# A two-layer recurrent block: norm sums placed a chunk ahead of the scatters, three buffers for gathered rows, the last shared products placed between maxima

## The chip, the cores and the metric

The kernel runs on one core of one Trainium2 chip. The metric is device time in microseconds of one execution; lower is better. PE is the matrix engine (PEld its weight loads), DVE the vector engine, ACT the scalar engine, POOL the GpSimd engine, SP the engine that issues most plain transfers. Each engine works through its own list of instructions in order and waits on semaphores.

## The reference, cut to what matters

Two layers, each `x = x + attention(norm(x)) * silu(feedforward(norm(x)))`, on 4 x 1024 tokens of width 256. The change touches the first layer's norm, its projections and its feed-forward part, which has a shared and a routed half:

```python
xn = _layernorm(x, axis=-1)                       # 4096 tokens, width 256
sb = sigmoid(xn @ gate_w.T) + gate_bias           # 32 experts in 4 groups of 8
# the 2 best groups of each token, then its 8 best experts among their 16
x_lat = xn @ fc1_w.T                              # width 128
h = relu2(jnp.einsum('tl,eil->eti', x_lat, w1)) * cw.T[:, :, None]
y_lat = jnp.einsum('eti,eli->tl', h, w2)
ffn = relu2(xn @ shared_up_w.T) @ shared_down_w.T + y_lat @ fc2_w.T
x = x + lora_attention(xn) * silu(ffn)            # 16 heads of 16
```

## The kernel before

The program has four parts, one after the other: `first_half`, the first attention, the gate network and the second attention. Only `first_half` changes. `first_half_plan` writes out one list of steps, and each engine's function walks through that list and issues its own share of each step, so the list sets the order on every engine. `first_half` has two stages.

**Chunks.** The 4096 tokens are cut into 8 chunks of 512 (c = 0 to 7). For a chunk, PE does twelve heavy steps in the table `heavy`: four `qk` (projection of queries and keys, L111 to L113, six 512-column matmuls each), two `values`, four `shared` (the up product of the shared half) and two `part` (its down product, L649). Between them stand the light steps of the next chunk, by the table `behind`: `sums` (DVE's statistics of the loaded rows, L713 to L718, and POOL's reciprocal root `rs`, L456), `begin` (DVE scales the rows, L723), `turn` (PE transposes them, L610; ACT and DVE split them into `xh` and `xl`), `gate` and `latent` (PE), `gate_turn`, and then on DVE the routing: `groups` (from L784), `chosen`, `eight`, `weigh`, `rank` (to L870). `place` (PE, L635 and L637) turns ranks into positions, `spot` (DVE, L875 to L891) makes indices, and `scatter` (POOL, L465) issues eight indirect transfers that write the chunk's latent rows, each with its 8 expert weights, to `latent_rows` in memory, sorted by group. `load` (SP, L377) brings the rows of `x` in two buffers `xt`. ACT copies each `qk` result to `f_aa`, DVE its low part, and SP stores it (two buffers).

**Slots.** After the last chunk, `count` and `slots` compute 19 slots (`NS`) of 512 rows, each of one group. For a slot POOL issues seven indirect gathers (`gather_slot`): four for the rows (`f_xg`, L483), two for the expert weights (`w_h`, `w_l`, L486) and one for `f_w` (L488); rows and weights have two buffers each. PE transposes the rows (`xturn`, L655), and for each of 8 experts does `up` (L111 to L113, three 512-column matmuls on the split rows `f_xlh`, `f_xll`) and `down` (L682, four 128-column fp32 products, which stand as eight in the trace). ACT does relu and square, DVE weighs and adds up `f_yac` (L953, L956), SP stores it (`y_store`, L440). `xturn` of slot n+1 stands in the list at expert 3 of slot n, `up` runs two experts ahead of `down`. At slots 12 and 13 the step `ahead` lets SP issue the loads of the first two attention units, and in the last four slots every second expert has a `max` (PE L171, DVE L180), the row maxima of the first attention unit. The wait on which the gathers of slot c+2 stand is in POOL's walk:

```python
elif k == "y_store" and c + 2 < NS:
    w.wait_ge(*P.filled(("down", c, GE - 1)))
    w.wait_ge(*P.emptied(("down", c, GE - 1)))
    gather_slot(e, c + 2)
```

`filled` is PE's count of a step, `emptied` the count of the engine that empties its PSUM bank, here DVE. After the slots, `both` and `rows` bring the first maxima to SP, which stores them for the first scores of the attention (PE L1252, ACT's exponential L1202).

Of the kernel before, what the change touches and what calls it, by code (L numbers as in the profile page):

```python
# [222 lines left out]
def first_half_plan():  # L223
# [6 lines left out]
    behind = {0: [("sums",)], 1: [("begin",)], 2: [("turn", 0), ("turn", 1)], 3: [("gate",), ("latent",)],  # L230
              4: [("gate_turn",)], 5: [("groups",)], 6: [("chosen",)], 7: [("eight",)], 8: [("weigh",)],
              9: [("rank",)], 10: [("place",)], 11: [("spot",), ("scatter",)]}
    first = {0: [("chosen", 0)], 1: [("eight", 0), ("w_shared",)], 2: [("weigh", 0)], 3: [("rank", 0)],
             4: [("place", 0), ("w_experts", 0)], 5: [("spot", 0), ("scatter", 0)], 7: [("w_experts", 1)],
             9: [("w_experts", 2)], 10: [("w_experts", 3)]}
    for c in range(NCH):
        if c + 2 < NCH:
            p.append(("load", c + 2))
        for n, x in enumerate(heavy):
            p.append((x[0], c, *x[1:]))  # L240
            if x[0] == "qk":
                p.append(("qk_rest", c, *x[1:]))
            if c == 0:
                p += first.get(n, [])
            if c + 1 < NCH:
                p += [(y[0], c + 1, *y[1:]) for y in behind[n]]
            elif n == 0:
                p += [("count",), ("slots",)]
# [3 lines left out]
    for x, (n, e) in enumerate(ups):  # L252
# [15 lines left out]
def first_half(nc, block, A, M, X):  # L268
    with ExitStack() as ctx:
# [27 lines left out]
        xg = [sb(f"xg{i}", [128, 4, ROW]) for i in range(2)]  # L297
# [31 lines left out]
        for s in plan:  # L329
# [6 lines left out]
            elif s[0] == "xturn":  # L336
                P.take(s, 2)
            elif s[0] in ("w_lora", "turn", "gate", "gate_turn", "latent", "qk", "values", "shared", "part", "place",
# [104 lines left out]
        def pool(e):  # L443
# [7 lines left out]
            for s in plan:  # L451
# [16 lines left out]
                elif k == "slots":  # L468
                    w.wait_ge(slots_set, 1)
                    w.wait_ge(tab_in, 16 * 2 * G)  # L470
                    for i in range(2):
                        w.wait_ge(rows_out[i], 128 * NCH // 2)
                    for n in range(2):
                        gather_slot(e, n)
# [5 lines left out]
        def gather_slot(e, n):  # L480
            at, by = slice(n % 2 * GE, n % 2 * GE + GE), wix[:, n:n + 1]
            for i in range(4):
                e.indirect_dma_start(xg[n % 2][:, i, :], None, X["x_rows"], bass.IndirectOffsetOnAxis(  # L483
                    ap=xix[:, n, i:i + 1], axis=0)).then_inc(xg_in[n % 2], 16)
# [1965 lines left out]
```

## Time and profile before

| | us |
|---|---|
| median of 3 runs | 3354.4 (3350.98 to 3356.95) |
| the profiled execution: its time | 3353.51 |
| the profiled execution: its span | 3351.7 |
| PE busy in the span | 2989.2 (89%) |
| DVE busy | 2083.2 (62%) |
| ACT busy | 1765.9 (53%) |
| POOL busy | 1376.0 (41%) |
| mean granted PE clock, as a share of full | 0.925 |

A row of a timeline has the start in us, the duration in us of the merged instructions, the engine, the line in the program, the operation with its tiles, the count, and in brackets how long the engine stood idle before it and what ended that. The engine names SPq and ACTq are the queues on which an engine issues transfers. "issue" stands where the profile shows nothing that was waited for.

### The profile page before, as it was taken

Reading aid. Unit: us, or ns where it says so; the run is one execution under the profiler, and the core shown is the slowest. Engines: PE = TensorE matmul, PEld = TensorE weight load, DVE = VectorE, ACT = ScalarE, POOL = GpSimd, SP = SyncE. Lnnn points to the kernel's source line nnn. Section 1 sums busy time; section 2 is a strip of 40 time slices with the busy share of each in tenths; the row PEclk is TensorE's granted clock in tenths of the full one; section 3 lists DMA queues with packets and bytes.
Section 4 is the critical chain, followed back from the end, with each engine's and each line's share of the span. In section 5 each row is a group of like instructions: output and inputs, shape, how many; then the busy total and the mean of one; then the engine's idle time right before and its main releaser. Section 6 shows DMA issues by size and latency. Waiting matters only on the chain. (4 is left out here: it accounts for less than half of the span.)

```text
span 3351.7 us, 64520 instructions
## 1 busy us (share of the span) xinstructions
PE 2989.2 (89%) x22748; PEld 2164.9 (65%) x22748; DVE 2083.2 (62%) x5675; ACT 1765.9 (53%) x4505; POOL 1376.0 (41%) x1972
## 2 busy tenths in 40 slices
PE   5777778688888889999979899999999999999999
PEld 4666677653333333444448788878888888878886
DVE  4445445476766768999856555565555655565556
ACT  2222555445555556777734455545555455545553
POOL 0222333322443332000010266657665676657663
PEclk8898989886768778999989999999999999999999
DMA  6422433631211122222032254445544454435442
GB/s 231 157 102 100 133 117 107 152 96 35 63 33 29 31 53 44 40 57 47 8 111 79 77 138 113 114 110 129 118 114 118 116 128 114 113 78 139 113 110 76
DMA packets 389004, 322.03 MB, mean 96 GB/s; under 512 B 218124, under 2 KB 310540, under 8 KB 388684
## 3 DMA queue, kind: packets, MB, share of 16 engines
q1 hardware_dynamic: 371644, 265.15, 32.3%
q0 software_dynamic: 14736, 43.84, 4.3%
q10 hardware_dynamic: 2304, 8.91, 0.7%
q8 instruction: 184, 3.01, 0.4%
q14 instruction: 136, 1.11, 0.1%
HBM read 138.21 MB, written 66.58 MB: 61 GB/s over the span
## 5 line engine op out<-in xcount | busy, mean ns | idle before, releaser
L2078 ACT ACTIVATE b_pp<-b_pp,b_nm 128x192 f32<-128x192 f32 (+2 forms) x1024 | 472.8, 463 | 472.9 <-DVE b_nm L2256 392.2
L1202 ACT ACTIVATE a_pt<-ps 128x512 f32<-128x512 f32 x1024 | 556.0, 594 | 312.2 <-PE ps L1252 274.8
L180 DVE TENSOR_REDUCE mx<-ps 128x2 f32<-128x1024 f32 x512 | 619.2, 1221 | 141.3 <-PE ps L171 107.3
L2048 POOL TENSOR_SCALAR b_pp<-b_pp,b_rc 128x192 f32<-128x192 f32 x960 | 389.4, 428 | 305.6 <-DVE b_rc L2265 305.6
L2277 DVE COPY b_pt<-ps 128x320 f32<-128x320 f32 (+2 forms) x336 | 166.3, 509 | 278.2 <-PE ps L2172 263.3
L1265 PE MATMUL ps<-a_pt,a_v 128*32 128x256 f32 x3072 | 277.9, 447 | 0.0
L2256 DVE CUSTOM_DVE_ANT_0 b_pp<-ps,b_mk 128x192 f32<-128x192 f32 x480 | 170.0, 354 | 124.2 <-PE ps L2150 124.2
L2207 PE MATMUL ps<-b_wo,b_oT 128*128 128x256 f32 x1024 | 241.7, 380 | 4.3 <-ACT b_vv L2071 3.7
L2207 PEld LDWEIGHTS ps<-b_wo,b_oT 128*128 128x128 f32 x1024 | 185.3, 190 | 26.4 <-ACT b_vv L2071 4.4
L956 DVE SCALAR_TENSOR_TENSOR f_yac<-ps,f_xg,f_yac 128x128 f32<-128x128 f32 x532 | 149.3, 344 | 80.3 <-PE ps L682 76.8
L2150 PE MATMUL ps<-b_kp,b_qp 64*128 64x192 f32 x1920 | 189.1, 336 | 9.6 <-DVE b_kp L2231 8.0
L2228 DVE TENSOR_TENSOR b_qf<-ps,xt 128x512 f32<-128x512 f32 x256 | 174.6, 682 | 29.9 <-PE ps L113 28.1
L2078 ACT ACTIVATION_READ_ACCUMULATOR b_pp<-b_pp,b_nm 128x1 f32 x1024 | 191.2, 187 | 0.0
L1185 POOL TENSOR_TENSOR a_s<-a_s,g 128x256 f32<-128x256 f32 x32 | 23.4, 731 | 404.7 <-DVE a_s L1346 404.5
L2150 PEld LDWEIGHTS ps<-b_kp,b_qp 64*128 64x128 f32 x1920 | 153.8, 187 | 47.9 <-issue 47.9
L682 PEld LDWEIGHTS ps<-f_w,f_sq 128*128 128x128 f32 x1216 | 170.4, 204 | 19.4 <-issue 3.9
L2071 ACT ACTIVATE b_vv<-ps 128x256 f32<-128x256 f32 x256 | 97.4, 381 | 159.9 <-PE ps L113 158.5
L2033 POOL TENSOR_TENSOR b_kp<-b_kp,b_rt 128x512 f32<-128x512 f32 x128 | 165.3, 1292 | 35.7 <-DMA b_rt<-b_qf 35.7
L2198 PE MATMUL ps<-b_pt,b_vs 128*64 128x128 f32 x960 | 173.6, 281 | 0.0
L2199 PE MATMUL ps<-b_pt,b_vs 128*64 128x128 f32 x960 | 173.5, 281 | 0.0
L682 PE MATMUL ps<-f_w,f_sq 128*128 128x128 f32 x1216 | 172.7, 288 | 0.8 <-DVE f_yac L956 0.8
L2256 DVE CUSTOM_DVE_ANT_0 b_pp<-ps,b_turned 128x192 f32<-128x192 f32 x480 | 169.5, 353 | 0.0
(351 smaller groups left out, 8048.2 us busy)
## 6 DMA issues: line engine op xcount, KB each, us to landing
b_rt<-b_qf SPq DMA_DIRECT2D x1024, 64.0 KB, 2.0
qk_parts<-f_aa SPq DMA_DIRECT2D x32, 512.0 KB
b_vs<-b_vv SPq DMA_DIRECT2D x120, 128.0 KB, 2.9
b_vb<-b_vv SPq DMA_DIRECT2D x120, 128.0 KB, 3.0
b_vs<-b_vv SPq DMA_DIRECT2D x120, 112.0 KB, 2.8
latent_rows<-f_rows ACTq DMA_DIRECT2D x16, 544.0 KB, 6.0
v_rows<-f_va_ SPq DMA_DIRECT2D x16, 512.0 KB
rl<-in_W1vT SPq DMA_DIRECT2D x32, 256.0 KB, 4.1
```

The costliest lines, as they stand in the source:

```text
L180: e.tensor_reduce(M["mx"][kh % 3][:, :, jt, h], P.pair(s), AX.X, ALU.max, negate=True).then_inc(P.free_sem(s), 1)
L682: m = e.matmul(P.ap(s)[:, i * 128:(i + 1) * 128], sq[d % 4][:, i * 128:(i + 1) * 128], w2[c % 2][:, s[2] * 128:(s[2] + 1) * 128], start=Tr ...
L1202: e.activation(pt[(4 * i + 2 * j + a) % 12][:, :], P.ap((*s, a)), ACT.Exp).then_inc(P.free_sem((*s, a)), 1)
L1265: m = e.matmul(P.ap(group)[32 * j:32 * j + 32, x], vs[b % 2][c][:, 4 * g + j, :], pt[(4 * i + j) % 12][:, x], start=c == half == 0, stop=c ...
L2048: m = e.tensor_scalar(x, x, r[:, 2 * u + h:2 * u + h + 1], 1.0, ALU.mult, ALU.mult)
L2078: e.activation(x, x, ACT.Exp, bias=nm[n % 4][:, c:c + 1], scale=-1.0, accum_out=sm[n % 4][:, c:c + 1]).then_inc(exp_done, 1)
L2150: m = e.matmul(scores(u, h), q[r, d:d + 128], keys, start=True, stop=True)
L2198: e.matmul(o0, vs[x][:, i + u, 0:64], y[:, 0, :], start=u == 0, stop=False)
L2199: e.matmul(o1, vs[x][:, i + u, 64:128], y[:, 1, :], start=u == 0, stop=False)
L2207: m = e.matmul(P.ap(s)[:, 0:256], oT[:, n % 2 * 4 + c, t * 128:(t + 1) * 128], wo[n % 2][:, c, :], start=c == 0, stop=c == 3)
L2228: e.tensor_tensor(qf[x % 2][:, :], P.ap(f), sin[:, t], ALU.mult).then_inc(sin_done, 1)
L2256: m = e.tensor_tensor_reduce(out=weights(n, u, h), in0=scores(u, h), in1=mask, scale=-0.125, scalar=3e38, op0=ALU.add, op1=ALU.min, accum_ ...
```

## The change

Three things are changed in the list and in what POOL issues.

**Chunks.** `sums` and `begin` of chunk c+2 now stand in chunk c, behind its last `qk` and its second `values` (table `ahead`); before, those of chunk c+1 stood behind its first two `qk`. The other light steps of chunk c+1 stand earlier in chunk c by about two heavy steps: `place` behind the third `shared` instead of the first `part`, `scatter` behind the fourth `shared` instead of the last `part`. The load of chunk c+2 stands behind the second `qk`.

**Slots.** The rows have three buffers, the weights two as before. The weights of slot c+2 are gathered once PE has ended the last `down` of slot c; the rows of slot c+3 once DVE has emptied it. At the start the order is weights 0, rows 0, weights 1, rows 1, rows 2, and the first weights no longer wait for the scatters.

**End.** The two `part` steps of the last chunk move from the end of the chunks to behind the slots, between the maxima 16, 17 and 18, and `both` stands ahead of the last `down`. The first attention's engines wait for the second of these `part` steps instead of the last `down`.

```diff
-    behind = {0: [("sums",)], 1: [("begin",)], 2: [("turn", 0), ("turn", 1)], 3: [("gate",), ("latent",)],
-              4: [("gate_turn",)], 5: [("groups",)], 6: [("chosen",)], 7: [("eight",)], 8: [("weigh",)],
-              9: [("rank",)], 10: [("place",)], 11: [("spot",), ("scatter",)]}
+    behind = {1: [("turn", 0), ("turn", 1)], 2: [("gate",), ("latent",)], 3: [("gate_turn",), ("groups",)],
+              4: [("chosen",)], 5: [("eight",)], 6: [("weigh",)], 7: [("rank",)], 8: [("place",)],
+              9: [("spot",), ("scatter",)]}
+    ahead = {3: [("sums",)], 5: [("begin",)]}
...
+    p += [("sums", 1), ("begin", 1)]
     for c in range(NCH):
-        if c + 2 < NCH:
-            p.append(("load", c + 2))
         for n, x in enumerate(heavy):
+            if x[0] == "part" and c == NCH - 1:
+                continue
             p.append((x[0], c, *x[1:]))
+            if c + 2 < NCH:
+                p += [(y[0], c + 2, *y[1:]) for y in ahead.get(n, [])]
...
+                if n == 1 and c + 2 < NCH:
+                    p.append(("load", c + 2))
...
             p.append(("max", (x - begin) // 2))
+            if x == len(ups) - 1:
+                p.append(("both", 0))
...
-    p += [("both", 0), ("max", 16), ("max", 17), ("rows", 0), ("max", 18)]
+    p += [("rows", 0), ("max", 16), ("part", NCH - 1, 0), ("max", 17), ("part", NCH - 1, 1), ("max", 18)]
...
-        xg = [sb(f"xg{i}", [128, 4, ROW]) for i in range(2)]
+        xg = [sb(f"xg{i}", [128, 4, ROW]) for i in range(3)]
...
+                    gather_weights(e, 0)
                     for i in range(2):
                         w.wait_ge(rows_out[i], 128 * NCH // 2)
...
-                elif k == "y_store" and c + 2 < NS:
-                    w.wait_ge(*P.filled(("down", c, GE - 1)))
-                    w.wait_ge(*P.emptied(("down", c, GE - 1)))
-                    gather_slot(e, c + 2)
...
+                elif k == "y_store":
+                    if c + 2 < NS:
+                        w.wait_ge(*P.filled(("down", c, GE - 1)))
+                        gather_weights(e, c + 2)
+                    if c + 3 < NS:
+                        w.wait_ge(*P.emptied(("down", c, GE - 1)))
+                        gather_rows(e, c + 3)
...
-        M["half_done"] = [P.filled(("down", NS - 1, GE - 1)), P.emptied(("down", NS - 1, GE - 1)),
+        M["half_done"] = [P.filled(("part", NCH - 1, 1)), P.emptied(("down", NS - 1, GE - 1)),
```

**A chunk on DVE.** These are DVE's rows in the order of the kernel before, from the second half of one chunk's first `qk` (`f_aa` is the low part of a `qk` result, BN rows and `f_va` are `sums`, `xt` is `begin`, `xl` the second half of `turn`, `f_va_` a `values` step, `f_sc` the turned gate, `f_sb_` the start of the routing).

```order
L768 SCALAR_TENSOR_TENSOR f_aa<-ps,bqk,f_aa 128x512
L713 BN_STATS f_st<-xt 128x6 x4
L716 BN_AGGR f_mv<-f_st 128x2 x4
L718 TENSOR_SCALAR f_va<-f_mv 128x4
L768 SCALAR_TENSOR_TENSOR f_aa<-ps,bqk,f_aa 128x512
L723 TENSOR_SCALAR xt<-xt,f_mv,f_rs 128x256 x4
L768 SCALAR_TENSOR_TENSOR f_aa<-ps,bqk,f_aa 128x512
L755 TENSOR_TENSOR xl<-ps,xh 128x512 x2
L768 SCALAR_TENSOR_TENSOR f_aa<-ps,bqk,f_aa 128x512
L777 TENSOR_TENSOR f_va_<-ps,bvb 128x16x16 x2
L763 COPY f_sc<-ps 128x128
L777 TENSOR_TENSOR f_va_<-ps,bvb 128x16x16 x2
```

The same place on DVE in the changed kernel, whose line numbers are higher by 18:

```order
L786 SCALAR_TENSOR_TENSOR f_aa<-ps,bqk,f_aa 128x512 x2
L773 TENSOR_TENSOR xl<-ps,xh 128x512 x2
L786 SCALAR_TENSOR_TENSOR f_aa<-ps,bqk,f_aa 128x512 x2
L731 BN_STATS f_st<-xt 128x6 x4
L734 BN_AGGR f_mv<-f_st 128x2 x4
L736 TENSOR_SCALAR f_va<-f_mv 128x4
L781 COPY f_sc<-ps 128x128
L802 TENSOR_TENSOR f_sb_<-f_sc,gbb 128x128
L806 MAX f_m<-f_sb_ 128x8 x16
L795 TENSOR_TENSOR f_va_<-ps,bvb 128x16x16 x2
```

`begin` no longer stands between the second and the third `qk`, ahead of `xl`; the statistics stand behind the fourth `qk`, for a later chunk, and the routing begins ahead of the first `values`.

**The end of a chunk on PE.** Before, PE goes from the last `shared` (`ws`) through half of the down product (`sdn`) to `place` (`f_sel`, `f_run`):

```order
L111 MATMUL ps<-xh,ws_h 128x512
L112 MATMUL ps<-xl,ws_h 128x512
L113 MATMUL ps<-xh,ws_l 128x512
L649 MATMUL ps<-sdn,f_hs 128x256 x8
L635 MATMUL ps<-f_sel,f_below 128x16
L637 MATMUL ps<-f_run,f_every 128x16
L649 MATMUL ps<-sdn,f_hs 128x256 x8
```

In the changed kernel PE's rows there are these:

```order
L653 MATMUL ps<-f_sel,f_below 128x16
L655 MATMUL ps<-f_run,f_every 128x16
L111 MATMUL ps<-xh,ws_h 128x512
L112 MATMUL ps<-xl,ws_h 128x512
L113 MATMUL ps<-xh,ws_l 128x512
L111 MATMUL ps<-xh,ws_h 128x512
L112 MATMUL ps<-xl,ws_h 128x512
L113 MATMUL ps<-xh,ws_l 128x512
L667 MATMUL ps<-sdn,f_hs 128x256 x16
```

`place`, which needs the rank from DVE, now stands ahead of the last `shared` and of both halves of the down product.

**The gathers on POOL.** Before, POOL's rows for one slot, with the semaphores that its walk waits for there (`bank7_full` counts PE's last `down` of the slot, `bank7_free` DVE's):

```order
L483 DMA f_xg<-latent_rows,f_xix 128x136 [waits bank7_free,bank7_full]
L483 DMA f_xg<-latent_rows,f_xix 128x136 x3
L486 DMA w_h<-w_high,f_wix 128x1024
L486 DMA w_l<-w_low,f_wix 128x1024
L488 DMA f_w<-in_w2T,f_wix 128x1024
```

And in the changed kernel:

```order
L504 DMA w_h<-w_high,f_wix 128x1024 [waits bank7_full]
L504 DMA w_l<-w_low,f_wix 128x1024
L506 DMA f_w<-in_w2T,f_wix 128x1024
L498 DMA f_xg<-latent_rows,f_xix 128x136 [waits bank7_free]
L498 DMA f_xg<-latent_rows,f_xix 128x136 x3
```

The weights stand ahead of the rows, and the rows are those of one slot later than before.

## Rows read from the trace of the kernel before

**Rows 1.** Waits from 340 to 760 us: total us, times, longest us.

```profile
PE ps L655 <- DMA f_xg<-latent_rows,f_xix: 67.8, 17, 8.7
PE ps L111 <- DMA f_w<-in_w2T,f_wix: 5.8, 6, 1.6
```

**Rows 2.** Timeline of PE, the slots around 410 to 425 us.

```profile
409.85 0.47 PE L111 MATMUL ps<-f_xlh,w_h 128*128 128x512 f32 x1 [1.34 <-DMA f_w<-in_w2T,f_wix]
...
411.43 0.48 PE L111 MATMUL ps<-f_xlh,w_h 128*128 128x512 f32 x1
...
421.99 1.12 PE L655 MATMUL ps<-ident,f_xg 128*128 128x128 f32 x4 [3.95 <-DMA f_xg<-latent_rows,f_xix]
```

**Rows 3.** The slots whole: us, then busy time, clock, DMA share, GB/s.

```profile
361.00:728.40 367.40, 292.84 (x1773) 255.54 (x1771) 199.12 (x638) 196.91 (x322) 112.67 (x119) 0.90 0.39 111
```

**Rows 4.** Timeline of PE: first `up`, two of the `max` steps, last `down`.

```profile
359.04 0.77 PE L111 MATMUL ps<-f_xlh,w_h 128*128 128x512 f32 x1 [6.95 <-issue]
...
692.74 0.50 PE L171 MATMUL ps<-xl,xh 48*128 48x512 f32 x2
...
696.56 0.51 PE L171 MATMUL ps<-xl,xh 48*128 48x512 f32 x2
...
727.35 1.16 PE L682 MATMUL ps<-f_w,f_sq 128*128 128x128 f32 x8
```

**Rows 5.** Timeline of POOL: gathers of two slots, and of slot 13's weights.

```profile
401.14 0.95 POOL L486 DMA_INDIRECT w_h<-w_high,f_wix  x1 [0.30 <-issue]
...
415.73 0.95 POOL L483 DMA_INDIRECT f_xg<-latent_rows,f_xix  x1 [11.14 <-issue]
...
420.74 0.95 POOL L486 DMA_INDIRECT w_h<-w_high,f_wix  x1 [0.30 <-issue]
...
592.08 0.95 POOL L486 DMA_INDIRECT w_h<-w_high,f_wix  x1 [0.30 <-issue]
```

**Rows 6.** Timeline of PE, slot 12, where slot 13's weights are first used.

```profile
606.29 0.48 PE L111 MATMUL ps<-f_xlh,w_h 128*128 128x512 f32 x1 [0.67 <-DMA f_w<-in_w2T,f_wix]
```

**Rows 7.** Timeline of PE in the chunks: two `part` steps, a `qk`, a `turn`.

```profile
203.73 3.69 PE L649 MATMUL ps<-sdn,f_hs 128*128 128x256 f32 x16 [1.44 <-ACT f_hs L564]
...
210.97 0.58 PE L111 MATMUL ps<-xh,wqkv_h 128*128 128x512 f32 x1
...
223.36 1.94 PE L610 MATMUL ps<-ident,xt 128*128 128x128 f32 x8 [7.84 <-DVE xt L723]
...
241.75 3.69 PE L649 MATMUL ps<-sdn,f_hs 128*128 128x256 f32 x16 [1.44 <-ACT f_hs L564]
```

**Rows 8.** Timeline of DVE in a chunk.

```profile
175.58 1.40 DVE L713 BATCH_NORM_STATS2 f_st<-xt 128x6 f32<-128x256 f32 x4
...
183.27 1.38 DVE L723 TENSOR_SCALAR xt<-xt,f_mv,f_rs 128x256 f32<-128x256 f32 x4 [5.15 <-POOL f_rs L456]
...
198.34 0.76 DVE L777 TENSOR_TENSOR f_va_<-ps,bvb 128x256 f32<-128x256 f32 x2 [2.64 <-DMA v_rows<-f_va_]
199.01 0.28 DVE L784 TENSOR_TENSOR f_sb_<-f_sc,gbb 128x128 f32<-128x128 f32 x1
...
206.72 0.17 DVE L870 TENSOR_TENSOR f_pick<-f_sel,f_pick 128x16 f32<-128x16 f32 x1
```

**Rows 9.** Timeline of POOL in that chunk.

```profile
172.27 1.03 POOL L465 DMA_INDIRECT latent_rows<-f_rows,f_tix  x1 [29.15 <-DVE f_rows L891]
...
182.19 1.04 POOL L456 TENSOR_TENSOR f_rs<-f_va,half 128x4 f32<-128x4 f32 x1
```

**Rows 10.** Timeline around the last chunk: PE `place`, DVE slot table, POOL first gather.

```profile
322.38 0.29 PE L635 MATMUL ps<-f_sel,f_below 128*128 128x16 f32 x2
...
332.37 0.23 DVE L930 CAST f_wix<-f_gs_ 128x19 uint32<-128x19 f32 x1
...
339.91 0.99 POOL L483 DMA_INDIRECT f_xg<-latent_rows,f_xix  x1 [4.03 <-DMA latent_rows<-f_rows,f_tix]
```

**Rows 11.** Timeline of PE at the start of the attention.

```profile
737.34 0.80 PE L1252 MATMUL ps<-xh,xl 50*128 50x512 f32 x2 [2.02 <-DMA xh<-n]
```

More of the change, by code:

```diff
@@ L245, in first_half_plan @@
             if c + 1 < NCH:
-                p += [(y[0], c + 1, *y[1:]) for y in behind[n]]
+                p += [(y[0], c + 1, *y[1:]) for y in behind.get(n, [])]
+                if n == 1 and c + 2 < NCH:
+                    p.append(("load", c + 2))
             elif n == 0:
@@ L337, in first_half @@
                 P.take(s, 2)
+            elif s[0] == "part" and s[1] == NCH - 1:
+                P.take(s, 2 + s[2])
             elif s[0] in ("w_lora", "turn", "gate", "gate_turn", "latent", "qk", "values", "shared", "part", "place",
@@ L470, in pool, with gather_rows, gather_weights @@
                     w.wait_ge(tab_in, 16 * 2 * G)
+                    gather_weights(e, 0)
                     for i in range(2):
                         w.wait_ge(rows_out[i], 128 * NCH // 2)
-                    for n in range(2):
-                        gather_slot(e, n)
-                elif k == "y_store" and c + 2 < NS:
-                    w.wait_ge(*P.filled(("down", c, GE - 1)))
-                    w.wait_ge(*P.emptied(("down", c, GE - 1)))
-                    gather_slot(e, c + 2)
-        def gather_slot(e, n):
+                    gather_rows(e, 0)
+                    gather_weights(e, 1)
+                    gather_rows(e, 1)
+                    gather_rows(e, 2)
+                elif k == "y_store":
[5 more added lines that the diff above has]
+                        gather_rows(e, c + 3)
+        def gather_rows(e, n):
+            for i in range(4):
+                e.indirect_dma_start(xg[n % 3][:, i, :], None, X["x_rows"], bass.IndirectOffsetOnAxis(
+                    ap=xix[:, n, i:i + 1], axis=0)).then_inc(xg_in[n % 3], 16)
+        def gather_weights(e, n):
             at, by = slice(n % 2 * GE, n % 2 * GE + GE), wix[:, n:n + 1]
-            for i in range(4):
-                e.indirect_dma_start(xg[n % 2][:, i, :], None, X["x_rows"], bass.IndirectOffsetOnAxis(
-                    ap=xix[:, n, i:i + 1], axis=0)).then_inc(xg_in[n % 2], 16)
             for x in "hl":
@@ L945, in vector @@
                     w.wait_ge(*P.filled(s))
-                    w.wait_ge(xg_in[c % 2], 64 * (c // 2 + 1))
+                    w.wait_ge(xg_in[c % 3], 64 * (c // 3 + 1))
                     if s[2] == 0 and c >= 2:
@@ L950, in vector @@
                         o, src = y[c % 2][:, i, :], P.ap(s)[:, i * 128:(i + 1) * 128]
[L951 removed]
+                        by = xg[c % 3][:, i, 128 + s[2]:129 + s[2]]
                         if s[2] == 0:
@@ L2331, in build @@
             "y_out": [ctx.enter_context(nc.semaphore(f"y_out{i}")) for i in range(2)],
-            **{n: [ctx.enter_context(nc.semaphore(f"{n}{i}")) for i in range(2)] for n in ("rows_out", "wg_in", "xg_in")},
+            **{n: [ctx.enter_context(nc.semaphore(f"{n}{i}")) for i in range(k)] for n, k in (("rows_out", 2), ("wg_in", 2), ("xg_in", 3))},
             "yg_in": ctx.enter_context(nc.semaphore("yg_in")),
```

5 lines of the change are left out of this document (2 added, 3 removed).

## The prediction, made before the changed kernel ran

> **What bounds the kernel now.** I read the profile in this order: the waits of the stage that changes, then the timelines of the engines that stand in them, then that stage's windows. Behind the first half nothing is edited; there PE is busy nearly throughout, so what the first half gains should arrive at the end unchanged.
>
> In the slots PE waits 17 times for gathered rows, 67.8 us in all, 8.7 at most [rows 1]. Over the 367.4 us of the slots PE is busy for 292.8, so 74.6 us are idle, and almost all of that is this wait [rows 3]. The granted clock there is 0.90 of full [rows 3]: after a wait PE runs at 1.2 GHz for some microseconds before it is back at 2.4. So 0.1 of 367 us is lost a second time, some 37 us of work at full clock. The reason for the wait is POOL's order: gathers of slot c+2 start only when DVE has emptied slot c (415.73), and PE wants the rows of that slot at expert 3 of the next one (421.99), after a wait of 3.95 [rows 2, 5].
>
> In the chunks the reader sees PE idle for 7.84 us per chunk before `turn`, and 1.44 before `part` [rows 7]. The first has its root on POOL: the reciprocal root stands behind eight scatter issues (172.27 to 182.19), DVE waits 5.15 for it, and PE for DVE [rows 8, 9].
>
> **The slots, the largest term.** At full clock one expert costs PE 1.58 us (409.85 to 411.43), I take 1.59 with the starts rounded [rows 2]. The parts of the new sum:
>
> - 19 slots x 8 experts x 1.59 = 241.7.
> - 18 `xturn` inside slots. The four transposes stand as 1.12 after a wait, at half clock [rows 2]; at full clock I take 0.45 to the next matmul, in all 8.
> - 16 maxima: two experts with one take 3.82 (692.74 to 696.56) against 3.18, so 0.64 each, 10.2 [rows 4].
> - The first slot starts cold after 6.95 of idle [rows 4]: estimate 4.
> - Slots 12 and 13, with SP's loads beside the gathers: 10, below.
> - Waits for weights as now: 5 [rows 1].
>
> That is 279. Before, the stage runs from the first `up` (359.04) to the end of the last `down` (727.35 and about 1.05), 369.4 [rows 4]. The gain is 90.
>
> Do the weights come in time? They have two buffers as before, so they can start only when PE has ended slot c. From the issue of the first of the three to landing it is 8.7 us (401.14, waited for until 409.85) [rows 2, 5]. In the change they stand ahead of the four row gathers, which take POOL 5.0 (415.73 to 420.74) [rows 5]. POOL starts about 0.8 after PE's last `down` (estimate: that is what it needs now after DVE's last sum), so they land at 9.5. PE wants them at expert 6 of the next slot: 6 x 1.59 + 0.45 = 10.0. So they just come in time, with 0.5 to spare, and the period of a slot is PE's 13.2, not the weights' 9.5 + 3.2 = 12.7. In slot 12, with SP's loads running, landing took 14.2 (592.08 to 606.29) [rows 5, 6]. There the period becomes 0.8 + 14.2 + 3.2 = 18.2, 5 over; two such slots cost the 10 above. The rows, now asked for three slots ahead, are no longer waited for; POOL's seven issues of 1.25 are 8.8 us of a 13.2 us period. Queued behind POOL's new first wait, on PE, are only the gathers themselves.
>
> **The chunks, nothing on the path.** `begin` for chunk c+2 now has a full chunk of lead, so the 7.84 before `turn` goes. What is late next is `place`. DVE's chain to it begins when the fourth `qk` is evacuated. At full clock PE needs for three `qk`, `turn`, gate, latent and the fourth `qk` about 11.3 us (estimate, six groups of 1.4 and `turn`, latent at 1.6 and 2.7), ACT 0.7 more: 12.0. From there DVE does the low part 0.7, `sums` 1.8, the copy 0.3, the routing from `groups` to `rank` 7.9 (199.01 to 206.9), both `values` 1.3, `begin` 1.3 [rows 8], together 13.3, and about 1 us of waiting for the `values` store, of which 2.64 is seen now [rows 8]. So the rank is there at 26.3, while PE stands before `place` at 18.7: a wait of some 7.6 us in the place of 7.84. Behind it on PE are now the last `shared` 1.4, the wait for ACT 1.44 and both `part` steps, 7.0 (203.73 to 210.97 less `place`) [rows 7], and after such a wait the clock is at half again for 3 to 6 us, which costs about 2. Period: 26.3 + 0.4 + 1.4 + 1.4 + 7.0 + 2 = 38.5, against 38.0 from 203.73 to 241.75 [rows 7]. Five chunks: no change. In chunk 6 `sums` and `begin` are missing, so its rank, and the last `place`, come 3 earlier. Chunk 0 starts sooner, but its end now stands behind DVE in the same way; I leave it at nothing, with 5 either way.
>
> **From the last `place` to the first `up`.** Now 322.38 to 359.04, 36.7 [rows 4, 10]. In the change: scatters from 3.6 after `place`, 9.9 of issuing [rows 9], 4.0 to landing [rows 10]: 17.5. The last chunk starts at 11.9, its slot table is done 6.5 later (332.37 lies that far behind the chunk's start) [rows 10], at 18.4; then three weight and four row gathers, 8.8, landing 1.6, transposes and split 2.0: 30.8. PE's own work there, 14.5 without `part`, is done at 26.4 and hides under it. Gain 6. Before, ACT and PE also lost time there to stalls without a named cause (6.95 "issue") [rows 4], which may return (bound: gain 1). With the 3 above, 9.
>
> **The end.** Two `part` steps, 7.0, go to where PE now waits about 6 us in four waits, the last being 2.02 for the stored maxima [rows 11]; their order puts the first score behind the second `part`. Cost 1.5; bounds -2 (the maxima reach SP 2 earlier, and PE keeps its clock) and +4.
>
> **The sum.** -90 - 9 + 1.5 = -97.5 on the profiled execution's 3353.5, which is 0.9 under the median of the runs: 3256.
>
> **Rivals.**
>
> *The weights take the place of the rows.* The 0.5 us of margin is thin. SP's store of `f_yac`, 256 KB, now starts beside the weights and no longer beside the rows; the gathers move 1.5 MB in 8.7 us, so it adds up to 1.4. Landing at 10.9 gives a period of 14.1, 0.9 more in 14 slots, 13 us, 3269. If shorter periods crowd the transfers and landing comes halfway to the loaded case, 12.3, the period is 15.5 and the time 3288. For it: the six waits for weights already seen. Against it: a DMA share of 0.39 on average [rows 3].
>
> The Trainium skill has a rule for this in "DMA: Bandwidth & Descriptors", section "Queues, rings and completion order": each DMA engine goes round the queue rows that have work, packet by packet, so being issued first on POOL's queue gives the weights no precedence over SP's transfers. The 14.2 against 8.7 agrees with that.
>
> *The wait before `place` does not come.* If DVE's chain were short enough, each of six chunks would run 6 to 8 us shorter, and the time would be about 3214. Against it: the routing's 7.9 us run without a gap between instructions, and the order ahead of it is fixed.
>
> *The slots don't change.* If the idle of PE had another cause behind it, such as POOL's issuing or DVE's sums, only the 9 would be left: 3346. Against it: DVE is busy for 199 of 367 us and POOL for 113 [rows 3].
>
> *Slower.* Were the engines that move data the bound once the period falls, so that weights landed 15.9 us after their issue or later in all slots, the period would be 19.9 and the gain gone; landing at 18 makes it 22, and 14 x 2.1 more puts the time near 3383. The loaded case, 14.2, is the worst seen.
>
> **How the numbers follow.** Forecast 0.62, between 3240 and 3272; weights late 0.20, 3265 to 3300; no wait at `place` 0.10, 3205 to 3235; slots unchanged 0.04; slower 0.04. The range 3228 to 3292 leaves out most of the last two, the fast half of the third and the tail of the second, 0.18. Within 0.2%, which is about what a measurement of this kernel can tell from no change, I put half of "slots unchanged", 0.02; faster 0.94, slower 0.04.
>
> **What the profile will show.** Right: no wait of the `xturn` transposes for `f_xg`; slots 13 to 14 us apart, slots 12 and 13 near 18; clock near 1.0 in the slots; waits for `f_w` in few of them; no wait of the `turn` transposes for `xt`, and in their place 7 to 8 us per chunk before `place` on DVE's `f_run`; chunks 38 us apart; the stretch before the first `up` 6 us shorter, unless ACT stalls. Wrong: waits for `f_w` in every slot, chunks of 31 us, or a gain in the slots that the attention gives back.

## The result and the profile after

The changed kernel takes 3332.8 us (median of 7 runs, 3328.4 to 3351.0), the kernel before 3356.8 (7 runs, 3351.0 to 3367.0): a ratio of 0.994, 95% interval 0.992 to 0.996. It is 0.6% faster, where 3% was forecast, and 3332.8 lies outside the range. The profiled execution took 3339.1 with a span of 3337.3, 14.4 less than before. Lines of the program are higher by 18 in places.

The two spans, cut at the same marks on PE (the last `place`, the first `up`, the end of the last `down`, the first score):

| stretch | before | forecast | after |
|---|---|---|---|
| start to last `place` | 322.4 | 319.4 | 330.8 |
| last `place` to first `up` | 36.7 | 30.8 | 45.6 |
| the slots | 369.5 | 279 | 330.6 |
| last `down` to first score | 8.8 | 10.3 | 13.5 |
| the rest | 2614.4 | 2614.4 | 2616.8 |

So the slots gave 39 of the 90, and the two stretches ahead of them, which should have given 9, took 17. The waits of the slots, to hold against [rows 1]:

```profile
engine line waited for: us in total, times, longest us
POOL w_h L504 <- PE ps L700: 168.6, 17, 19.7
ACT f_xlh L561 <- remote: 78.0, 16, 5.6
DVE f_yac L974 <- remote: 57.1, 18, 5.3
...
PE ps L700 <- DVE f_yac L974: 25.8, 14, 4.0
...
PE ps L700 <- issue: 20.5, 15, 3.0
...
PE ps L111 <- DMA f_w<-in_w2T,f_wix: 0.6, 1, 0.6
```

PE's wait for `f_xg` is gone, as the change intends, and it hardly ever waits for `f_w`. In its place ACT and DVE wait about once a slot, for something that the view calls remote: a semaphore moved at a moment at which no instruction of this program ended that could have moved it. Which one it was shows in one slot. First POOL's timeline, from the end of one slot to the end of the next:

```profile
393.76 0.94 POOL L504 DMA_INDIRECT w_h<-w_high,f_wix  x1 [19.70 <-PE ps L700]
395.01 0.95 POOL L504 DMA_INDIRECT w_l<-w_low,f_wix  x1 [0.31 <-issue]
396.26 0.94 POOL L506 DMA_INDIRECT f_w<-in_w2T,f_wix  x1 [0.30 <-issue]
397.50 0.96 POOL L498 DMA_INDIRECT f_xg<-latent_rows,f_xix  x1 [0.30 <-issue]
...
401.26 0.94 POOL L498 DMA_INDIRECT f_xg<-latent_rows,f_xix  x1 [0.30 <-issue]
410.87 0.94 POOL L504 DMA_INDIRECT w_h<-w_high,f_wix  x1 [8.66 <-PE ps L700]
```

And the same slot on PE, ACT and DVE:

```profile
398.09 0.60 PE L673 MATMUL ps<-ident,f_xg 128*128 128x128 f32 x4
399.23 1.05 PE L700 MATMUL ps<-f_w,f_sq 128*128 128x128 f32 x8
402.85 1.16 PE L700 MATMUL ps<-f_w,f_sq 128*128 128x128 f32 x8 [1.86 <-issue]
406.26 0.94 PE L700 MATMUL ps<-f_w,f_sq 128*128 128x128 f32 x6 [1.55 <-DVE f_yac L974]
...
398.03 0.63 ACT L593 ACTIVATE f_sq<-rl 128x512 f32<-128x512 f32 x1
403.84 0.60 ACT L561 ACTIVATE f_xlh<-ps 128x512 fp32r<-128x512 f32 x1 [5.18 <-remote]
...
396.70 1.13 DVE L974 SCALAR_TENSOR_TENSOR f_yac<-ps,f_xg,f_yac 128x128 f32<-128x128 f32 x4 [0.46 <-PE ps L700]
401.67 1.12 DVE L974 SCALAR_TENSOR_TENSOR f_yac<-ps,f_xg,f_yac 128x128 f32<-128x128 f32 x4 [3.84 <-remote]
```

PE transposes at 398.09 and should be done at 398.7. ACT, which waits for nothing but that, copies at 403.84. DVE waits in the same way for a `down` that should have ended at 398.25. In the trace's list of semaphore updates PE's own counts stand late: the one of this `down` at 401.64, that of the transposes at 403.82, and those of the three steps behind it within 0.2 us more. I call this the hold. The trace records when PE's matmuls start and when its counts move; the ends are modelled, so it can't tell whether the products were late or only their counts. Both of PE's banks for `down` are then full, so PE stops too, and a slot takes 17.1 us (393.76 to 410.87) in place of 13.2. The granted clock is 0.97 over the slots, as forecast (0.90 in [rows 3]).

In the chunks PE now waits for `f_run`, as forecast, and the rows behind that wait answer to [rows 7]:

```profile
170.21 0.58 PE L653 MATMUL ps<-f_sel,f_below 128*128 128x16 f32 x2 [7.29 <-DVE f_run L886]
...
175.40 9.42 PE L667 MATMUL ps<-sdn,f_hs 128*128 128x256 f32 x32 [1.44 <-ACT f_hs L582]
184.47 0.58 PE L111 MATMUL ps<-xh,wqkv_h 128*128 128x512 f32 x1
```

In windows of that stretch and over the chunks (the third column from the end is the granted clock, the first busy column PE):

```profile
170.20:172.50 2.30, 2.29 (x8) 2.01 (x9) 1.04 (x6) 0.00 (x0) 0.00 (x0) 0.50 0.00 0
172.50:175.40 2.90, 1.46 (x4) 0.67 (x3) 0.93 (x3) 1.23 (x2) 1.03 (x1) 0.50 0.01 3
...
178.00:180.00 2.00, 2.00 (x6) 1.55 (x6) 0.00 (x0) 0.00 (x0) 1.53 (x2) 0.50 0.20 70
180.00:182.00 2.00, 2.00 (x11) 1.77 (x10) 0.00 (x0) 0.60 (x1) 1.39 (x3) 1.00 0.10 35
...
130.00:300.00 170.00, 131.30 (x614) 106.86 (x614) 74.14 (x400) 47.29 (x78) 37.48 (x39) 0.82 0.28 101
```

The clock is at 0.50, which is 1.2 GHz, from the end of the wait until 180, with the wait for ACT of 1.44 in between. Over the chunks it is 0.82. The same window of before has 0.90:

```profile
130.00:300.00 170.00, 123.36 (x635) 104.49 (x634) 79.80 (x413) 49.62 (x80) 44.04 (x45) 0.90 0.29 107
```

PE is now busier for fewer instructions. From the third `place` to the seventh (128.6 to 283.2 before, 129.4 to 292.9 after) these steps stand 38.65 us apart before and 40.9 after.

### The profile page after: what moved, and what is told of

It is laid out like the page before. It is cut to its first block and busy times, and to the rows that moved or that the text cites. A ratio compares the mean times of both kernels' runs of the same rounds, so it can differ in the third digit from the quotient of the medians.

```text
span 3337.3 us, 64500 instructions
## 1 busy us (share of the span) xinstructions
PE 2995.8 (90%) x22748; PEld 2152.8 (65%) x22748; DVE 2075.8 (62%) x5675; ACT 1759.7 (53%) x4505; POOL 1374.7 (41%) x1972
## 5 line engine op out<-in xcount | busy, mean ns | idle before, releaser
L700 PEld LDWEIGHTS ps<-f_w,f_sq 128*128 128x128 f32 x1216 | 160.7, 197 | 76.9 <-DVE f_yac L974 36.9
```

The lines of the kernel that those rows point to most:

```text
L700: m = e.matmul(P.ap(s)[:, i * 128:(i + 1) * 128], sq[d % 4][:, i * 128:(i + 1) * 128], w2[c % 2][:, s[2] * 128:(s[2] + 1) * 128], start=Tr ...
```

## The experiments

Every time below stands beside runs of the kernel before on the same chip. The stretch behind the last `down` took 2606 to 2633 us in the profiled runs of kernels that share it, so single runs are read by their stages, not by their total.

**e1: the slots' part alone**, chunks and end as before (the diff's hunks for `xg`, `gather_weights` and `gather_rows`).

```diff
+                    gather_weights(e, 0)
                     for i in range(2):
                         w.wait_ge(rows_out[i], 128 * NCH // 2)
+                    gather_rows(e, 0) ... gather_rows(e, 2)
```

> The change of the slots alone; chunks and end as before. In the changed kernel the slots run from the first up at 376.36 to the last down at about 706.9, 330.6 us against 369.4: 38.8 less. Theory A (what the slots lose against my 279 is made inside the slots, PE's count of finished steps coming late around each xturn): 19 slots 17 us apart here too, about 39 us less than before, less up to 8 for stores of the last chunk that stand beside the earlier gathers: 3315 to 3323. Theory B (the slots suffer from the new chunk order or the moved part steps, for example from the state in which they start): periods near 13 to 14 us, 3265 to 3285.

Measured: 3318.9, ratio 0.989 (0.985 to 0.993). Slots mostly 16 to 18 us apart, the hold in each, though a shorter one (ACT's remote waits for the transposes are 56.2 us in 16, against 78.0 in the changed kernel, behind the same seven gathers), 326.5 us from the first `up` to the end of the last `down`. Theory A: the hold belongs to the slots. But the first `up` stands at 379.5, 20.5 later than before, although the chunks are the old ones.

**e2: the chunks' part alone** (the tables `behind` and `ahead` of the diff).

> The new order of the chunks alone; slots, gathers and end as before. In the changed kernel the last place stands 8.4 us later than before (330.81 against 322.38) and the first up 17.3 later. Theory A (the new order itself makes each chunk 1 to 2 us longer, since PE waits 7.3 before place and then runs both part steps at 1.2 GHz): 8 to 10 us slower than before, 3362 to 3366. Theory B (the loss comes only from the earlier gathers and the missing part steps behind the last chunk): within 3 us of before. My prediction's step: no change in the chunks, 3 less.

Measured: 3364.1 against 3348.1, ratio 1.0045 (1.001 to 1.008): slower. Places 40.9 apart, the last at 332.7. Theory A in the chunks, and my "no change" is out; but 16 us slower is more than its 8 to 10, and the time falls into its band only because the kernel before was faster on this chip.

**e3 and e4: which transfer makes the hold.** e3 gathers no rows from slot 3 on, where the slots take those of slots 0 to 2 again; e4 issues them only when the weights have landed.

```diff
 e3
-                    if c + 3 < NS:
-                        w.wait_ge(*P.emptied(("down", c, GE - 1)))
-                        gather_rows(e, c + 3)
 e4
+                        w.wait_ge(wg_in[c % 2], 48 * (c // 2 + 2))
                         gather_rows(e, c + 3)
```

> The changed kernel without the row gathers of slots 3 to 18: those slots take again the rows of slots 0 to 2, so the values differ. Weights are gathered as in the change. Theory A (the transfer or the issue of the rows holds up PE's finished counts): no wait of f_xlh on xturn above 1 us, slots 13 to 14 us apart, about 3285 to 3295. Theory B (the weights' 1.5 MB hold them up): the wait of 4 to 5 us stays, slots 16 to 17 apart, 3325 to 3340.

> The changed kernel, but POOL issues the rows of slot c+3 only when the weights of slot c+2 have landed, some 9 us after their issue, so that the two don't run at once. Theory A (the rows hold up PE's counts while they land): the hold no longer stands at xturn, 4 us into the slot, but 9 to 16 us into the slot, as long as before; time within 10 us of the changed kernel. Theory B (the weights hold it up until they have landed): hold still at xturn, ending with the weights. Theory C (only both together do): no hold, slots 13 to 14 apart, 3285 to 3300.

e3: 3264.8. No remote wait at all in the slots; POOL's first issue of a slot, each waiting for PE's last `down`:

```profile
404.41 0.95 POOL L501 DMA_INDIRECT w_h<-w_high,f_wix  x1 [9.73 <-PE ps L697]
417.57 0.94 POOL L501 DMA_INDIRECT w_h<-w_high,f_wix  x1 [9.73 <-PE ps L697]
```

13.16 us apart, and 276.5 us for the slots where I had summed 279. So the sum was close for a kernel without the hold, in part by luck: slots 12 and 13 cost 13.5 more than two others, where I had 10, and the 5 for weights in the other slots didn't come. e4: 3293.0, slots mostly 14.6 to 16.2 apart; the remote waits shrink but don't go, since POOL now issues four rows and at once the next three weights. Between theories B and C of that run, it is nearest to C.

**e5 and e6: is it the store, or where the rows go?** e5 (on e1) lets SP store a slot's sums only when the next rows have landed. e6 (on the changed kernel) gathers the rows into buffers that nobody reads.

```diff
 e5
                     w.wait_ge(*P.emptied(("down", c, GE - 1)))
+                    if c + 3 < NS:
+                        w.wait_ge(xg_in[c % 3], 64 * (c // 3 + 2))
                     e.dma_start(
 e6
-                        gather_rows(e, c + 3)
+                        for i in range(4):
+                            e.indirect_dma_start(junk[c % 2][:, i, :], None, X["x_rows"], ...
```

> The change of the slots alone, but SP stores the sums of slot c only when the rows of slot c+3 have landed, so that the 256 KB store no longer runs beside weights and rows. Theory A (store and rows together hold up PE's counts): no hold around xturn, slots 13 to 14 us apart, 3265 to 3280. Theory B (rows behind weights suffice): the hold of 3 to 5 us stays, slots 16 to 17 apart, 3310 to 3325.

> The changed kernel; the rows of slots 3 to 18 are gathered at the same places and in the same way, but into two buffers that nobody reads, and the slots take the rows of slots 0 to 2 again, so the values differ. Theory A (it is the transfer that holds up PE's counts, wherever it goes): hold as in the changed kernel, slots 16 to 17 apart, 3325 to 3340. Theory B (a wait on the rows themselves, or writing into buffers that PE and DVE read, is what stops it): no hold, slots 13.2 apart, 3262 to 3270 as without the rows.

e5: 3335.7, above both bands; `f_xlh` still waits up to 5.2 us per slot (69.5 in 15), so it isn't the store. e6: 3342.1, just above theory A's band, mostly 5.1 to 5.2 as in the changed kernel, slots about 17 apart: no one waits for the rows themselves, their gathers are enough.

**e7 and e8: ahead of the first `up`.** e7 is e1 with the first gathers as before, behind the scatters and in the old order. e8 adds e4's wait.

```diff
-                    gather_weights(e, 0)
                     for i in range(2):
                         w.wait_ge(rows_out[i], 128 * NCH // 2)
-                    gather_rows(e, 0)
-                    gather_weights(e, 1)
-                    gather_rows(e, 1)
+                    for n in range(2):
+                        gather_rows(e, n)
+                        gather_weights(e, n)
                     gather_rows(e, 2)
```

> The change of the slots alone with the gathers of the first slots as before (behind the scatters; rows, weights, rows, weights), then the rows of slot 2. With the change of the slots alone the first up stood at 379.5, 20.5 us later than before. Theory A (the loss ahead of the first up comes from issuing the first weights ahead of the last chunk's stores and of everything else): first up at 359 to 365, time 15 to 20 us below the change of the slots alone, about 3300. Theory B (the two additional row gathers or the three buffers make the loss): first up stays at 375 or later, time as the change of the slots alone, 3315 to 3325.

> Chunks and first gathers as before, slots as changed, and the rows of slot c+3 issued only when the weights of slot c+2 have landed. If the three findings add up (slots about 15.1 apart, no loss ahead of the first up, chunks of 38.6 instead of 40.9): 3255 to 3275, below both kernels. If the hold only moves to another place: 3295 to 3310.

e7: 3308.2, ratio 0.984 (0.980 to 0.988); first `up` at 356.05, 23.5 earlier than e1. In e1 the first gathers fell into the last chunk, and ACT's row and PE's show what that did:

```profile
362.63 0.60 ACT L567 ACTIVATE rl<-ps 128x512 f32<-128x512 f32 x1 [24.34 <-remote]
...
367.48 10.09 PE L657 MATMUL ps<-sdn,f_hs 128*128 128x256 f32 x32 [22.34 <-ACT f_hs L572]
379.52 0.47 PE L111 MATMUL ps<-f_xlh,w_h 128*128 128x512 f32 x1 [1.51 <-issue]
```

ACT had waited 24.3 us for a `shared` step of PE, and PE then 22.3 for ACT: the hold again, over eighteen gathers in line right behind eight scatters. e8: 3288.5, 0.9775 (0.974 to 0.981), between its two bands (3255 to 3275 and 3295 to 3310): some hold is left, with remote waits of DVE and ACT behind rows and next weights.

**e13 to e16: number, bytes or source.** All on e3 or e6. e13 and e16: one and two junk rows per slot instead of four. e14: no rows, but the third weight gather as four of a quarter each. e15: junk rows out of a table that the kernel never writes.

```diff
 e13, e16
-                        for i in range(4):
+                        for i in range(1):      (e16: 2)
 e14
-            e.indirect_dma_start(w2[n % 2][:, :], ...
+            for i in range(4):
+                e.indirect_dma_start(w2[n % 2][:, i * 256:i * 256 + 256], ...
 e15
-                 junk[c % 2][:, i, :], None, X["x_rows"], ... xix[:, c + 3, i:i + 1]
+                 junk[c % 2][:, i, 0:128], None, A["w2T"], ... wix[:, c:c + 1]
```

> As the run with rows gathered into buffers that nobody reads (3342, slots 17 us apart), but one row gather of 128 rows per slot instead of four; values differ as there. Theory A (it is the gather that stands behind the three of the weights, not the amount): PE's counts are held from its issue until it lands, 2 to 4 us per slot, slots 15 to 17 apart, 3300 to 3330. Theory B (the amount counts): a quarter of the hold, about 1 us or less, slots 13.2 to 14.2 apart, 3262 to 3285.

> As the run without row gathers (3265, slots 13.2 apart, no hold), but the third weight gather, 512 KB, is made as four of 128 KB, so that six gathers stand in line with the bytes of three; the values differ. Theory A (the number of gathers in line makes the hold): PE's counts are held for 2 to 5 us per slot, slots 15 to 17 apart, 3300 to 3340. Theory B (the rows' own size or source makes it): no hold, slots 13.2 to 13.5 apart (POOL needs 3.8 us more, the last lands about 1 later), 3262 to 3280.

> As the run with rows gathered into buffers that nobody reads (3342, hold of 5 us, slots 17 apart), but the four gathers take 512-byte rows out of the second weights' table, an input that the kernel never writes. Theory A (the source doesn't matter): hold and time as there, 3325 to 3345. Theory B (reading what the kernel wrote makes the hold): no hold, slots 13.2 apart, 3262 to 3280.

> As the runs with rows gathered into buffers that nobody reads, with two row gathers per slot behind the three of the weights, five in line; values differ as there. With one (four in line): no hold, 3283, slots 13.2 apart; with four (seven in line): hold of 5.1 at most in every slot, 3342, slots 17.0 apart. Theory A (more than four in line make the hold): a hold of 1 to 3.5 us in every slot, slots 14 to 16 apart, 3295 to 3325. Theory B (the limit is higher, or it is the length of the line in time): no hold, 3275 to 3290.

| gathers in line at a slot's end | run | wait of ACT for the transposes | slots apart | all slots | time |
|---|---|---|---|---|---|
| 3 weights | e3 | none | 13.2 | 276.5 | 3264.8 |
| 3 weights, 1 row | e13 | 0.8 | 13.2 | 277.5 | 3283.4 |
| 3 weights, 2 rows | e16 | 2.2 | 14.1 to 14.6 | 291.3 | 3279.1 |
| 6 weights (same bytes as 3) | e14 | 3.6 | 15.6 | 327.6 | 3311.7 |
| 3 weights, 4 rows, other source | e15 | 3.6 | 16 to 17.5 | 318.4 | 3323.8 |
| 3 weights, 4 rows | e6 | 5.1 | about 17 | 330.0 | 3342.1 |

These are single runs on three chips, on which the kernel before took 3338 to 3358, so their times compare only roughly; the slots are read from the traces. The 327.6 of e14 also holds a remote wait of DVE of 15.0 us in the first slot. The totals also hold what the stretches around the slots did: e13 began its slots at 382.4, e3 at 373.4, e14 at 371.2. ACT's row for the transposes in e13, e16 and e14, one each; in the first the bracket names PE:

```profile
418.68 0.60 ACT L566 ACTIVATE f_xlh<-ps 128x512 fp32r<-128x512 f32 x1 [0.87 <-PE ps L678]
```

```profile
416.72 0.60 ACT L566 ACTIVATE f_xlh<-ps 128x512 fp32r<-128x512 f32 x1 [2.19 <-remote]
```

```profile
439.13 0.60 ACT L560 ACTIVATE f_xlh<-ps 128x512 fp32r<-128x512 f32 x1 [3.64 <-remote]
```

e14 tells most: without any row gather, and with the same bytes, six in line make the hold. e13's four make a small one, as theory B of that run had it: the transposes' count moves 0.8 us behind their modelled end, where it moves 0.01 behind it in e3, and the slots take as long as there (277.5 us against 276.5). e16's five make 2.2, as its theory A had it, though its time is that of theory B. So from e13 to e16, e14 and e6 each further gather adds some 1.4 us, near the 1.25 that POOL needs to issue one. The traces show where this comes from: in these four the count mostly moves 1.0 to 1.6 us after POOL has issued the last gather of the line, whatever their number. e15 (3323.8, just under its band) says that the source isn't needed, though with rows of 512 bytes instead of 544 the hold is shorter than with the same number in e6, as it is in e1 with the rows themselves; the number isn't all.

**e9 to e12 and e17: mending it.** e9 is e7 with the four rows issued one by one behind the `down` of experts 4, 5, 5 and 6 of the next slot. e10 is e2 with `place`, `spot` and `scatter` back at their old places. e11 is e9 and e10 together, e12 the changed kernel (moved parts and all) with these mendings. e17 is e12 with one row behind the weights and three behind expert 4, so that never more than four stand in line.

```diff
 e9
-                        gather_rows(e, c + 3)
+                        for i in range(4):
+                            w.wait_ge(*P.filled(("down", c + 1, (4, 5, 5, 6)[i])))
+                            e.indirect_dma_start(xg[c % 3][:, i, :], ...
 e10
-              4: [("chosen",)], 5: [("eight",)], 6: [("weigh",)], 7: [("rank",)], 8: [("place",)],
-              9: [("spot",), ("scatter",)]}
+              4: [("chosen",)], 5: [("eight",)], 6: [("weigh",)], 7: [("rank",)], 10: [("place",)],
+              11: [("spot",), ("scatter",)]}
 e17
-                            w.wait_ge(*P.filled(("down", c + 1, (4, 5, 5, 6)[i])))
+                            if i:
+                                w.wait_ge(*P.filled(("down", c + 1, 4)))
```

> Chunks, first gathers and end as before, slots as changed, but the four row gathers of slot c+3 are issued one by one behind the downs of experts 4, 5, 5 and 6 of slot c+1, when the weights of slot c+2 have about landed. Theory A (PE's counts are held up only while several gathers of rows and weights stand in line together): no hold, slots 13.2 to 14 us apart, 17 x 3 to 4 us less than with the gathers in line (3308): 3250 to 3265. Theory B (any row gather in flight beside PE's work holds up its counts): slots 15 to 17 apart, 3285 to 3310.

> The new order of the chunks alone, but place, spot and scatter stand where they stood before the change (behind the first and the second part). With the change of the chunks alone the places stood 40.9 us apart against 38.65 before, since PE waits 7.3 for DVE's rank and then runs both parts at 1.2 GHz. Theory A (the rank is ready 26 us into the chunk, so a place behind the first part, 25 us into it, waits little, and the clock stays up): places 33 to 36 apart, 15 to 30 us less than before: 3325 to 3345. Theory B (DVE or ACT is the bound of a chunk whatever the order): 38 to 40 apart, no faster than before.

> The two last ones together (chunks in the new order with place late, first gathers as before, row gathers spread), end as before. If the gains add up: 3220 to 3240; if the one takes from the other, as the changed kernel's chunks took from its slots: 3250 or more.

> The changed kernel with all three mended: place late, first gathers as before, row gathers spread; the two last parts stand between the last maxima as in the change. My prediction put the moved parts at 1.5 us more (-2 to +4) and hid PE's own work ahead of the first up: 0 to 5 us more than the same without the moved parts. Rival: the parts' 7 us ahead of the first up are on the path there, so that moving them gains 3 to 7.

> As the changed kernel with all three mended (3231; slots 14.1 apart, waits of 14 us in all on late counts), but never more than four gathers in line: behind the three of the weights at the slot's end only one row gather, the other three behind the down of expert 4 of the next slot. Theory A (the number in line is what counts): no hold, slots 13.2 to 13.6 apart, 8 to 15 us less: 3215 to 3225. Theory B (the weights' landing, which e9 showed late in some slots, is the limit now): 3228 to 3240, with waits for f_w.

e9: 3284.4, ratio 0.9785 (0.974 to 0.983), slots mostly 14.1 apart, just under theory B's band: in most slots the four rows still stand in one line, 1.25 us apart (418.08 to 421.84 in one of them), and POOL itself then waits 1.7 us for PE's late count before it issues the next weights at 424.47. e10: 3309.9, 0.990 (0.985 to 0.994), better than its band; places 31.1 apart, and the clock in the window of the chunks is 1.00:

```profile
184.68 3.69 PE L653 MATMUL ps<-sdn,f_hs 128*128 128x256 f32 x16 [1.44 <-ACT f_hs L568]
189.79 0.37 PE L639 MATMUL ps<-f_sel,f_below 128*128 128x16 f32 x2 [1.42 <-DVE f_run L872]
...
130.00:300.00 170.00, 154.55 (x833) 128.85 (x831) 94.79 (x505) 63.16 (x105) 51.42 (x53) 1.00 0.38 137
```

e11: 3234.6, 0.966 (0.961 to 0.971): the two add up. e12: 3231.3, 0.963 (0.960 to 0.967): the moved parts are worth nothing that can be told, their two intervals overlap. e17: 3213.1, 0.960 (0.957 to 0.963), the lowest time of all. Its interval overlaps that of e12 too, but its slots show the difference: they stand mostly 13.1 to 13.6 apart and take 284.4 us, against 297.7 in e12. No remote wait of ACT on `xturn` is left, though the transposes' counts still come 0.8 to 1.2 us late and DVE has one remote wait of 11.5, in the first slot:

```profile
372.48 0.94 POOL L507 DMA_INDIRECT w_h<-w_high,f_wix  x1 [1.74 <-PE ps L703]
...
376.22 0.95 POOL L496 DMA_INDIRECT f_xg<-latent_rows,f_xix  x1 [0.31 <-DVE f_yac L977]
380.77 0.95 POOL L496 DMA_INDIRECT f_xg<-latent_rows,f_xix  x1 [3.60 <-PE ps L703]
...
385.58 0.95 POOL L507 DMA_INDIRECT w_h<-w_high,f_wix  x1 [1.36 <-PE ps L703]
```

## Why the prediction was wrong

**The slots, 279 us forecast, 330.6 measured.** The step that failed is "so they just come in time, with 0.5 to spare, and the period of a slot is PE's 13.2". The first half is right: waits for `f_w` came to 0.6 us in the changed kernel, and in e3, at the short period, to 10.4 us, two waits, where I had 10 for slots 12 and 13. The second half took it that PE's step is known to ACT and DVE as soon as PE has made it, a wait that the sum put at nothing without a reason. With seven gathers in line it isn't, for up to 5.6 us per slot. The changed kernel's slots take 54.1 us more than those of e3, which differs in the row gathers alone: that is the whole of the 51.6 missing. My sum without it, 279, is 2.5 above e3.

No rival named this. The weights' rival can't be read off the changed kernel, whose longer period leaves the weights more time; in e3, at 13.2 us a slot and with the store beside the weights, they kept pace in all but those two slots. The arbitration rule of the Trainium skill ("DMA: Bandwidth & Descriptors", section "Queues, rings and completion order"), on which that rival drew, thus cost nothing in the other slots of e3. "The slots don't change" and the slower rival are out.

The trace of before held the hold. It stood in the 6.95 "issue" ahead of the first `up` [rows 4], behind fourteen gathers, which I bounded as a gain of 1 instead of asking for its cause: the count of those transposes moved at 357.60, 5.5 us behind their modelled end, and ACT's row for them says remote. It stood more plainly in the first attention, which I left aside because nothing is edited there. POOL issues lines of mostly eight gathers there (`a_yg`), and ACT waits remote 11 times:

```profile
357.62 0.60 ACT L543 ACTIVATE f_xlh<-ps 128x512 fp32r<-128x512 f32 x1 [2.23 <-remote]
...
1055.46 1.03 POOL L1162 DMA_INDIRECT a_yg<-routed_rows,yix  x1 [9.66 <-PE ps L1271]
...
1064.32 0.95 POOL L1162 DMA_INDIRECT a_yg<-routed_rows,yix  x1 [0.30 <-issue]
...
1067.40 1.09 ACT L1202 ACTIVATE a_pt<-ps 128x512 f32<-128x512 f32 x2 [6.06 <-remote]
```

From 740 us on, the waits of before list `ACT a_pt L1202 <- remote: 33.6, 11, 6.1`. Of PE's counts behind the slots, every one that the trace shows more than 1 us late stands in one of these lines or within 3 us behind it. In the slots of before the seven gathers stood in line as well, but rows first: PE had then already stopped for the rows, and when it went on, with only the weights still to land, the transposes' counts came 0.01 us late.

**The chunks, no change forecast, 2.25 us more each.** The new wait before `place` was forecast at 7.6 and is 7.29; the start of a chunk to `place` at 26.3 and is 26.6 (184.47 to the next `place` at 211.1). What was mis-sized is what follows it, "after such a wait the clock is at half again for 3 to 6 us, which costs about 2": it is at half for 9.8 us, and from `place` to the next chunk PE needs 14.26 (170.21 to 184.47) where I had 12.2 with those 2. So a chunk takes 40.9 and not 38.5. The mean chunk of before is 38.65, a little above the one that I compared with. The shorter last period (37.9 against 39.2) gave back 1.4 of the 3 that I had for it. What I didn't ask is what a later `place` would do. e10 shows that most of the wait of 7.29, and with it the slow clock, came from `place` standing two steps too early.

**Last `place` to first `up`, 30.8 forecast, 45.6 measured.** I let the first weights start at once and hid PE's, ACT's and DVE's own work under the gathers. That work was what they held up: in the changed kernel ACT waits 8.70 for a store of `f_aa` and DVE 10.44 for one of `f_va_`, both issued beside some 3 MB of gathers, and `xturn` stands behind them:

```profile
360.40 0.69 ACT L571 ACTIVATE f_aa<-ps,bqk 128x512 fp32r<-128x512 f32 x1 [8.70 <-DMA qk_parts<-f_aa]
...
372.97 0.76 DVE L795 TENSOR_TENSOR f_va_<-ps,bvb 128x256 f32<-128x256 f32 x2 [10.44 <-DMA v_rows<-f_va_]
...
373.78 1.12 PE L673 MATMUL ps<-ident,f_xg 128*128 128x128 f32 x4 [14.19 <-DVE f_va_ L795]
376.36 0.77 PE L111 MATMUL ps<-f_xlh,w_h 128*128 128x512 f32 x1 [1.46 <-issue]
```

With the old order (e7) the loss is gone. In the changed kernel it is the stores and not the hold: none of PE's counts between the last `place` and the first `up` stands more than 0.02 us late in the trace. In e1 it was the hold. Another 2.3 came earlier: PE reached the last chunk 14.2 us after `place`, not 11.9, again at the lower clock.

**The end, +1.5 forecast (-2 to +4), +4.7 measured.** The two parts cost 9.1, the first partly at half clock (0.53 from 708.9 to 712), where I had 7.0; of the four waits two stayed, of 1.3 each:

```profile
705.84 1.16 PE L700 MATMUL ps<-f_w,f_sq 128*128 128x128 f32 x8
708.31 0.27 PE L197 MATMUL ps<-ident,nm 128*16 128x128 f32 x1 [1.31 <-DVE nm L190]
...
708.94 5.41 PE L667 MATMUL ps<-sdn,f_hs 128*128 128x256 f32 x16
...
714.71 3.72 PE L667 MATMUL ps<-sdn,f_hs 128*128 128x256 f32 x16
...
720.18 0.50 PE L171 MATMUL ps<-xl,xh 48*128 48x512 f32 x2 [1.32 <-DVE mx L180]
720.53 0.39 PE L1270 MATMUL ps<-xh,xl 50*128 50x512 f32 x2
```

## What to carry to other kernels

When a wait is removed, ask what it kept apart: here the wait for rows had kept PE idle while seven gathers stood in line, and an unexplained "issue" or "remote" wait elsewhere in the same trace was the sign of what would come. Look for such waits in the parts that the change leaves alone as well: the plainest rows stood there, and they still do in e17. Gathers on POOL are best counted, not only timed: with four in line at a slot's end and the other three half a slot later, the slots took 284.4 us, where they took 330.6 with all seven at once. And a step on which PE waits is best put so late in the order that its input is surely there, since the wait costs its length and then the clock of all that follows it.

## What the runs showed of the hardware

In the slots, with three indirect gathers in line behind each other on POOL's queue (e3), PE's counts for the transposes reached ACT 0.01 us behind their modelled end; with four, five, six and seven they came about 0.8, 2.2, 3.6 and 5.1 us late (3.6 with seven in e15, and about that in e1), although PE went on starting matmuls until its banks were full, and then came together, within 0.2 us. With four to seven they mostly came 1.0 to 1.6 us after POOL's last issue of the line. Destination, source and a store beside them aren't needed; four small gathers in the place of one of the same bytes are enough. In the first attention lines of eight gathers held counts for up to 8.9 us, in the kernel before too.

Number alone doesn't decide. Ahead of the first `up` of the changed kernel, counts at 356.8, 358.2 and 359.6 came on time, with four, six and seven gathers issued since 351.7. The scatters of the chunks, eight issued one behind the other, made no such wait in the changed kernel, and two, of 3.3 and 2.7 us, in e10; in the last chunk of before they held a count for 3.8 us. Small holds of some 2 us on DVE also followed the four in line of e9 and e17. Why PE's counts are held, whether it is the gathers' transfers or POOL's work of issuing them, and whether the limit lies in gathers, descriptors or time, stays open; only the numbers are shown.

The Trainium skill, "SBUF — State Buffer", section "SBUF: two separate sides", says that transfers and engines use separate ports and that neither can slow the other. The starts of PE's matmuls agree with that until its banks are full; PE's counts, 5.1 us late beside gathers, slowed ACT, DVE and then PE all the same. No run here shows whether a port has anything to do with it.
